# A decoder layer in which the projection stage is split otherwise among the engines and the DMA order of the first batches changes

**Profile.** One profiled execution on the slowest core, in us unless ns is written; L12 is line 12 of the kernel. 1 busy time (PEld: TensorE's weight loads), 2 busy tenths in 40 slices (PEclk: granted clock), 3 DMA queues, 4 the chain that ended last, 5 costly groups with the idle time before them and its releaser, 6 DMA issues.

```text
span 598.6 us, 11817 instructions
## 1 busy us (share of the span) xinstructions
PE 537.9 (90%) x4097; PEld 305.7 (51%) x4097; DVE 448.5 (75%) x1284; ACT 329.1 (55%) x665; POOL 166.0 (28%) x331
## 2 busy tenths in 40 slices
PE   4875999974988999999999999988999999999993
PEld 3753676653665555455554554554544544544441
DVE  2988998864788988788888888663676776776754
ACT  2542577654665878778777877874343242332220
POOL 3544556643664443222323223210000000000000
PEclk9987899998899999999999999997999999999998
DMA  8888868878523315324152457204314413414310
GB/s 187 206 180 153 222 226 189 180 169 171 168 77 64 62 43 109 84 64 97 51 119 57 89 97 126 64 9 136 125 35 131 143 48 124 145 36 142 127 36 18
DMA packets 51502, 67.44 MB, mean 113 GB/s; under 512 B 6450, under 2 KB 39386, under 8 KB 48730
## 3 DMA queue, kind: packets, MB, share of 16 engines
q1 hardware_dynamic: 50178, 66.09, 44.9%
q10 hardware_dynamic: 1264, 0.59, 0.4%
HBM read 55.39 MB, written 11.27 MB: 111 GB/s over the span
## 4 chain that ended last, share of the span: by engine, by line
PE 43%; issue 30%; DMA 11%; DVE 9%; POOL 3%; ACT 2%; SPq 1%; POOLq 0%; DVEq 0%; ACTq 0%
PE banks L853 12%; PE banks L815 11%; PE banks L832 10%; DMA qc_d<-qc_parts 9%; DMA qks_d<-kc_region 2%; DVE row_max L1368 2%; PE banks L882 1%; PE banks L864 1%; DMA kc_region<-in_ctx 1%; PE banks L1047 1%; PE banks L871 1%; ACT p_region L1149 1%; PE banks L835 1%; DVE kc_region L1326 1%; DVE ln_stats L1338 1%
## 5 line engine op out<-in xcount | busy, mean ns | idle before, releaser
L1149 ACT ACTIVATE p_region<-banks 128x512 f32<-128x512 f32 (+1 forms) x384 | 197.4, 563 | 71.8 <-PE banks L835 37.0
L1368 DVE TENSOR_REDUCE row_max<-banks 128x1 f32<-128x512 f32 x256 | 158.2, 681 | 22.5 <-PE banks L815 22.3
L815 PE MATMUL banks<-kc_region,q_region 96*128 96x512 bf16 x256 | 97.5, 382 | 6.4 <-DVE row_max L1368 5.4
L1363 DVE CUSTOM_DVE_ANT_0 banks<-banks,mask_qk 128x256 f32<-128x256 f32 (+1 forms) x256 | 83.4, 388 | 23.4 <-PE banks L815 22.9
L832 PE MATMUL banks<-q_region,kc_region 128*128 128x256 bf16 x512 | 97.1, 274 | 0.8 <-ACT p_region L1149 0.5
L1251 ACT ACTIVATE kc_region<-banks 128x512 f32<-128x512 f32 x64 | 38.2, 597 | 103.0 <-PE banks L1047 102.5
L1557 DVE TENSOR_TENSOR kc_region<-kc_region,banks 128x512 f32<-128x512 f32 x64 | 43.9, 686 | 43.3 <-PE banks L1052 29.6
L853 PE MATMUL banks<-p_region,v_cross 128*18 128x256 f32 x1024 | 68.4, 386 | 0.0
L832 PEld LDWEIGHTS banks<-q_region,kc_region 128*128 128x128 bf16 x512 | 49.1, 99 | 35.0 <-ACT p_region L1149 6.1
L1035 PE MATMUL banks<-kc_region,ks_region 128*128 128x512 f32 x128 | 65.2, 593 | 0.0
L815 PE MATMUL banks<-ks_region,q_region 96*128 96x256 bf16 (+1 forms) x256 | 44.9, 263 | 18.2 <-issue 13.9
(11 more groups left out here) (157 smaller groups left out, 819.8 us busy)
## 6 DMA issues: line engine op xcount, KB each, us to landing
kc_region<-wt_d SPq DMA_DIRECT2D x128, 128.0 KB, 2.9
kc_region<-kc_d SPq DMA_DIRECT2D x24, 384.0 KB
q_region<-qks_d SPq DMA_DIRECT2D x72, 64.0 KB
ks_region<-qks_d SPq DMA_DIRECT2D x24, 192.0 KB
q_region<-qc_d SPq DMA_DIRECT2D x72, 64.0 KB
qks_d<-kc_region SPq DMA_DIRECT2D x16, 192.0 KB, 5.6
kc_region<-in_k_plain SPq DMA_DIRECT2D x3, 896.0 KB
kc_d<-prep_region SPq DMA_DIRECT2D x6, 384.0 KB, 8.6
```

What stands on the lines that cost most here:

```text
L815: mm = nc.tensor.matmul(bank[:, at:at + keys], q_stack[0:KMAX, n, h, j * P:(j + 1) * P], k_stack[0:KMAX, n, h, k0:k0 + keys], start=True, ...
L1149: nc.scalar.activation(probs[k.name][:, g % 2, h % G, at:at + size], pass2_bank(x, fill)[:, 0:size], ACT.Exp).then_inc(s.p_ready, 1)
L1363: red = nc.vector.tensor_tensor_reduce(out=scores, in0=scores, in1=mask_qk[:].rearrange("p n k -> p (n k)")[:, 0:keys], scale=-1.0, scalar ...
L1368: red = nc.vector.tensor_reduce(row_max[:, j, h:h + 1], pass1_bank(x, fill)[:, at:at + keys], AX_X, ALU.max, negate=True)
```

**Old kernel.**

- median of 3 runs: 597.54 us (595.11 to 600.21)
- the profiled execution: 600.35 us, span 598.6 us
- TensorE (PE) busy: 537.9 us, 90%
- VectorE (DVE) busy: 448.5 us, 75%
- ScalarE (ACT) busy: 329.1 us, 55%
- GpSimd (POOL) busy: 166.0 us, 28%
- DMA: 67.44 MB, mean 113 GB/s
- chain that ended last: PE 43%, issue 30%, DMA 11%, DVE 9%

**Task.**

```python
qkv = x @ W_qkv; q, k, v = split(qkv)
attn = softmax(q @ k.T * scale + alibi, masked)          # self attention
x = layernorm(x + (attn @ v) @ W_out)
Q, K, V = x @ Wq + bq, ctx @ Wk + bk, ctx @ Wv + bv
x = layernorm(x + (softmax(Q @ K.T * scale) @ V) @ Wo + bo)
scores = softmax(x @ classifier.T)                       # 32 experts and 8 that pass x on, 6 of them taken
x = layernorm(x + sum_e w_e * (silu(x @ Wg_e.T) * (x @ Wu_e.T)) @ Wd_e.T + zero_w * x)
```

**Modification.** In the projection stage the fp32 copies of the projected values (`qkc`) are gone: VectorE subtracts the high part directly from the PSUM bank. The copy of the turned context goes from VectorE to ScalarE, and so does the middle part of the cross keys, which ScalarE makes one batch later. Queries and cross keys have semaphores of their own, and five part buffers take the place of three. SyncE stores the key parts of batches 6, 7, 0 and 1 in step 0, of 2 and 3 in step 1, of 4 and 5 in step 2 (before: all eight in step 0). The constant rows of the cross key stacks are loaded in steps 3 to 5 (before: 2 to 4), and the keys of the cross batches 0 to 2, which were loaded in steps 2 to 4, are loaded like all others two steps ahead, in steps 6 to 8. In the last cross batch the turns of expert weights and the routing begin one turn earlier.

```diff
@@ -41,7 +41,7 @@
 PASS1_BANKS, PASS2_BANKS = (0, 1, 5), (2, 3, 4)
 KMAX = SEL0
 LEAD = 3 * G
-FFN_T = 6
+FFN_T = 5
 NBUF = 3
 SCALE = 1.0 / float(np.sqrt(np.float32(HD)))
 EPS = 1e-5
@@ -60,7 +60,7 @@
 N_RAW = 7
 W_BUFS = 8
 N_QK_STORES = 2
-PART_BUFS = 3
+PART_BUFS = 5
 N_STACK = TERMS + PARTS
 N_CONST = 3
 PADE = 32
@@ -189,9 +189,8 @@
         c_in = [prep_kc(NCT * D).rearrange("p (n d) -> p n d", n=NCT) for _ in range(B)]
         x_t = [prep_early(S) for _ in range(2)]
         c_t = [prep_early(SC) for _ in range(2)]
-        WQKC = 2 * S + SC
-        qkc = [prep_early(WQKC) for _ in range(2)]
-        rest = [prep_kc(WQKC) for _ in range(2)]
+        qk_rest = [prep_early(2 * S) for _ in range(2)]
+        kc_rest = [prep_early(SC) for _ in range(2)]
         w_qkv, w_q, w_k = prep_early(3 * D), prep_early(D), prep_early(D)
         qk_parts = [prep_kc(PARTS * S).bitcast(BF16).rearrange("p (a t) -> p a t", a=PARTS) for _ in range(PART_BUFS)]
         kc_parts = [carve(PARTS * SC // 2).bitcast(BF16).rearrange("p (a t) -> p a t", a=PARTS)
@@ -278,7 +277,8 @@
         xt_ready, ct_ready = sem("xt_ready"), sem("ct_ready")
         qk_full, ck_full, v_full, cv_full = sem("qk_full"), sem("ck_full"), sem("v_full"), sem("cv_full")
         qk_read, ck_read, v_read, cv_read = sem("qk_read"), sem("ck_read"), sem("v_read"), sem("cv_read")
-        split_step, rest_ready, split_done = sem("split_step"), sem("rest_ready"), sem("split_done")
+        qk_high, qk_low, qk_split = sem("qk_high"), sem("qk_low"), sem("qk_split")
+        ck_high, ck_low, ck_split = sem("ck_high"), sem("ck_low"), sem("ck_split")
         qk_stored = [sem(f"qk_stored{n}") for n in range(PART_BUFS)]
         kc_stored = sem("kc_stored")
 
@@ -417,13 +417,13 @@
 
             def store_qk(b):
 
-                sp.wait_ge(split_done, 2 * b + 1)
+                sp.wait_ge(qk_split, b + 1)
                 for k in range(2):
                     sp.dma_start(qks_d[b, k].rearrange("a p t -> p a t"), qk_parts[b % PART_BUFS][:, :, k * S:(k + 1) * S])\
                         .then_inc(qk_stored[b % PART_BUFS], 16)
 
             def store_kc(b):
-                sp.wait_ge(split_done, 2 * b + 2)
+                sp.wait_ge(ck_split, b + 1)
                 sp.dma_start(kc_d[b].rearrange("a p t -> p a t"), kc_parts[b]).then_inc(kc_stored, 16)
 
             row = lambda name: a[name].rearrange("(o n) -> o n", o=1)
@@ -508,7 +508,7 @@
                 sp.dma_start(qc_d[f].rearrange("a p t -> p a t"), qc_parts[:]).then_inc(s.qc_stored, 16)
 
             def load_ffn_small():
-                for s, n in ((split_done, 2 * B), (qk_full, B), (ck_full, B), (v_full, B), (cv_full, B), (kc_stored, 16 * B)):
+                for s, n in ((ck_split, B), (qk_split, B), (qk_full, B), (ck_full, B), (v_full, B), (cv_full, B), (kc_stored, 16 * B)):
                     sp.wait_ge(s, n)
                 sp.dma_start(wc_raw, a["L0_ffn_classifier_weight"]).then_inc(raw_loaded, 16)
                 sp.dma_start(ebias, row("L0_ffn_e_score_correction_bias").broadcast_to([P, ET])).then_inc(raw_loaded, 16)
@@ -537,23 +537,20 @@
 
             def during(i, fin, far, gone):
 
-                if i == 0:
-                    for b in range(B):
-                        store_kc(b)
-                elif far:
-                    if far.kind.masked or far.b >= NBUF:
-                        load_keys(far)
-                    load_queries(far, range(TERMS))
+                if i and far:
+                    load_keys(far)
                 if gone and gone.kind.masked:
                     store_query(gone)
-                if 2 <= i < 2 + NBUF:
-                    if i == 2:
+                if i and far:
+                    load_queries(far, range(TERMS))
+                for b in {0: (6, 7, 0, 1), 1: (2, 3), 2: (4, 5)}.get(i, ()):
+                    store_kc(b)
+                if NBUF <= i < 2 * NBUF:
+                    if i == NBUF:
                         sp.wait_ge(kc_stored, 16 * B)
                         for n in range(PART_BUFS):
                             sp.wait_ge(qk_stored[n], 16 * N_QK_STORES * len(range(n, B, PART_BUFS)))
-                    early = Batch(CROSS, i - 2)
-                    load_plain(early.n)
-                    load_keys(early)
+                    load_plain((B + i - NBUF) % NBUF)
                 if i == B - 2:
                     load_ffn_small()
                 if i == 2 * B - 2:
@@ -714,11 +711,15 @@
                             pool.wait_ge(max_put, nxt.maxima_put(0))
                         repeat_max(nxt, 1)
 
+            def last_part(part, rest, low, split, b):
+                pool.wait_ge(low, b + 1)
+                nc.gpsimd.tensor_tensor(part[:, 2], rest[b % 2], part[:, 1], ALU.subtract).then_inc(split, 1)
+
             for b in range(B):
-                for i, part in enumerate((qk_parts[b % PART_BUFS], kc_parts[b])):
-                    pool.wait_ge(rest_ready, 2 * b + i + 1)
-                    nc.gpsimd.tensor_tensor(part[:, 2], rest[b % 2][:, i * 2 * S:(i + 1) * 2 * S], part[:, 1], ALU.subtract)\
-                        .then_inc(split_done, 1)
+                last_part(qk_parts[b % PART_BUFS], qk_rest, qk_low, qk_split, b)
+                if b:
+                    last_part(kc_parts[b - 1], kc_rest, ck_low, ck_split, b - 1)
+            last_part(kc_parts[B - 1], kc_rest, ck_low, ck_split, B - 1)
 
             pool.wait_ge(const_made, N_CONST)
             pool.wait_ge(w_loaded, 16 * N_LATER)
@@ -1000,12 +1001,12 @@
                         if t >= FFN_T:
                             for item in ffn_items(t):
                                 turn_ffn(item)
-                        if t == 6:
+                        if t == 5:
                             turn_x2(0)
-                        elif t == 7:
+                        elif t == 6:
                             pe.wait_ge(wt_read[0], 1)
                             logits(0)
-                        elif t == 13:
+                        elif t == 12:
                             turn_weights(0)
 
             first = Batch(SELF, 0)
@@ -1099,25 +1100,35 @@
                 act.wait_ge(x_turned, b + 1)
                 nc.scalar.copy(x_t[u], banks[:, 0, 0:S]).then_inc(xt_ready, 1)
 
+            def copy_c(b, u):
+                act.wait_ge(c_turned, b + 1)
+                nc.scalar.copy(c_t[u], banks[:, 1, :]).then_inc(ct_ready, 1)
+
+            def middle_keys(b):
+
+                act.wait_ge(ck_read, b + 1)
+                nc.scalar.copy(kc_parts[b][:, 1], kc_rest[b % 2]).then_inc(ck_low, 1)
+
             def prepare(b, u, uses):
                 part = qk_parts[b % PART_BUFS]
                 if not is_batch(b, B - 1):
                     copy_x(b + 1, (u + 1) % 2)
                 act.wait_ge(qk_full, b + 1)
-                after(act, split_step, 2 * b - 3)
                 after(act, qk_stored[b % PART_BUFS], 16 * N_QK_STORES * (b // PART_BUFS))
-                nc.scalar.copy(part[:, 0], banks[:, 2, :])
-                nc.scalar.copy(qkc[u][:, 0:2 * S], banks[:, 2, :]).then_inc(qk_read, 1)
+                nc.scalar.copy(part[:, 0], banks[:, 2, :]).then_inc(qk_high, 1)
+                if not is_batch(b, B - 1):
+                    copy_c(b + 1, (u + 1) % 2)
                 act.wait_ge(ck_full, b + 1)
                 if is_batch(b, 0):
                     act.wait_ge(proj_loaded, 16 * N_PROJ)
-                after(act, split_step, 2 * b - 2)
-                nc.scalar.activation(kc_parts[b][:, 0], banks[:, 3, :], ACT.Identity, bias=bk_col[:])
-                nc.scalar.activation(qkc[u][:, 2 * S:WQKC], banks[:, 3, :], ACT.Identity, bias=bk_col[:])\
-                    .then_inc(ck_read, 1)
+                nc.scalar.activation(kc_parts[b][:, 0], banks[:, 3, :], ACT.Identity, bias=bk_col[:]).then_inc(ck_high, 1)
+                if b:
+                    middle_keys(b - 1)
 
             copy_x(0, 0)
+            copy_c(0, 0)
             pairs_of_batches(prepare)
+            middle_keys(B - 1)
             nc.scalar.mul(bq_col[:], bq_raw[:], SCALE).then_inc(sems["self"].qc_ready, 1)
             act.wait_ge(const_made, N_CONST)
 
@@ -1222,11 +1233,11 @@
                             for item in ffn_items(t):
                                 if item % 2:
                                     copy_ffn(item)
-                        if t == 6:
+                        if t == 5:
                             copy_x2(0)
-                        elif t == 8:
+                        elif t == 7:
                             exp_logits(0)
-                        elif t == 13:
+                        elif t == 12:
                             copy_weights(0)
                         elif t == 15:
                             nc.scalar.activation(silu_g[0][:, 0:1], neg_half[:, 0:1], ACT.Silu).then_inc(silu_loaded, 1)
@@ -1287,29 +1298,26 @@
             permute(wck_by_dim, w_k, 1.0)
             dve.wait_ge(ones_made, 2)
 
```

(46 more changed lines are left out.)

**Predicted.** The prediction took VectorE, then TensorE, to bound the projection, and stores behind bulk key loads to stall the self attention: 597.5 - 8 - 7 - 2 = 580.5 us, given as 581 us, range 572 to 590 us.

**After the run.** Change in run time: -3.8%.

The changed kernel took 577.57 us (median of 4 runs, 574.26 to 579.05) beside 598.88 us of the kernel before (4 runs): the ratio is 0.9615 with a 95% interval of 0.9568 to 0.9663, 23 us less by this ratio (the two medians are 21.3 us apart). The profiled execution took 579.05 us, with a span of 577.2 us (before: 598.6).

The account below looks back on a forecast made before the run.

Parts of the forecast that it names:

- 8 us for the projection: Projection up to 55 us: VectorE sheds 13 to 14 us, TensorE limits next, about a fifth of roughly 38 us goes.
- 7 us for the self attention: Self attention, 110 to 150 us: TensorE 8.6 us short of nine tenths busy; moving 3.5 MB of key loads returns 7 us.
- 2 us for the clock and smaller waits: Counted beside the self attention's 7 us: 2 us back for the clock and for smaller waits.
- Five part buffers: Projection: they remove ScalarE's wait for a store, 10.2 us in the chain of waits, counted within the 8 us.
- The strongest way to the other side: First three cross batches: late key loads stall each by some 8 us, eating both gains, 600 us; 0.03 slower by over 1%.
- the stores of cross queries: Self attention: the chain of waits lies on these stores, up to 21 us, behind three bulk loads of cross keys.

**Why the prediction was right, and where its steps were off.**

The forecast was 581 us (572 to 590) and the kernel took 577.57 us. It named the two places where most of the gain lay. Its terms were off in size, and a third gain was left out: it counted 8 us for the projection, 7 us for the self attention and 2 us for the clock and smaller waits, 17 us together; between marks in the profiled executions 3.4, 14.0 and, in the last cross batch, 4.0 us went, 21.4 us together. That one term was too high while the others were too low or missing brought the sum closer than the terms were, and that part is luck.

**The main cause is the order of the transfers.** The kernel before loaded the keys of the first three cross batches, 3.5 MB, in the third to fifth of the sixteen attention steps, where the loads for the next self batches then stood behind them; TensorE stood still for up to 6.45 us before a score matmul, and four self steps took 75.1 us together. With the DMA order alone put into the kernel before, these four took 61.2 us and the kernel 14.6 us less (ratio 0.9758). With the early keys alone put back into the changed kernel the four took 80.9 us and the whole gain was gone (ratio to before 0.9980).

**The self attention was forecast to give 7 us, with 2 more for the clock and smaller waits, and gave 14.** The mechanism, that the early key loads stall it and moving them frees it, was right, and the size was off. The forecast took the busy time that TensorE lacked from 110 to 150 us, 8.6 us, and discounted it. That reading is low. At a lower granted clock TensorE counts as busy for less work: from 150 to 160 us, at 0.79, it was busy 9.49 us for 110 matmuls before, and 9.33 us for 130 at 1.00 after. And the stall reached beyond 150 us. The count of matmuls says more, 345 in these 40 us before and 481 after, and at the rate of after the missing 136 are 11 us (136 / 481 x 40); the time between like points of the steps (75.13 against 61.16 us) has it all.

**The projection was forecast to give 8 us. It ended 10.5 us earlier, and most of that was given back.** As the forecast said, VectorE lost the copy and the cast, and TensorE became the limit (9.96 of 10 us busy from 30 to 40 us). But SyncE issued the loads of the third self batch only 3.5 us earlier, at 55.8 instead of 59.3 us, and TensorE then waited 4.25 us in front of the matmul that needs them. In the changed kernel 3.4 of the 10.5 us were left after three self steps. With only the experts' turns put back (a kernel that is the same up to there) 6.3 us were left, so the share varies from run to run. Alone the projection stage was worth 7.0 us (ratio 0.9883).

**Five part buffers were to take away ScalarE's wait for a store of parts, within the 8 us.** They shortened it from 6.7 to 3.1 us. With three buffers in the changed kernel it was 7.9 us and the first score matmul came 6.8 us later, but the kernel took 580.32 us (ratio 0.9651, beside 0.9615 with five), and the intervals overlap. That the buffers are worth anything at the end is not shown.

**The last cross batch was left out.** The change turns the expert weights and routes one to two turns earlier, which the forecast did not price. With that alone put back, the way from the seventh cross batch to the experts took 26.3 instead of 23.3 us. TensorE waited 3.03 instead of 2.08 us for the routing, and the granted clock fell to a mean of 0.72 in the 6 us behind it instead of staying at 1.00. The gain hangs on the clock: in another kernel with the early turns the wait was 2.07 us, the clock fell all the same, and this way took 24.9 us. In the time of the whole kernel the part is not clear of the noise.

**The strongest way to the other side did not happen.** It was that cross keys loaded only two steps ahead would stall the first cross batches. From the seventh self batch to the seventh cross batch the kernel took 201.04 us before and 201.05 us after. Its price was also added up wrongly: three stalls of 8 us on top of 580.5 us are 604.5 us, and not 600.

**How the stall reached TensorE was read from the wrong rows.** The forecast pointed at the stores of cross queries in the chain of waits. With a second buffer for these, in the kernel before, GpSimd waited for none of them, and the kernel took 598.41 us beside 600.87 us (ratio 0.9964, interval up to 1.0005), with TensorE still for 6.43 us at the same matmul. The late stores were another effect of the same bulk loads; what counted was the loads of the next self batch. The forecast of 581 us didn't hang on this, as it removed the bulk loads and not the wait.

The parts alone, 7.0 and 14.6 us from the ratios and 3.0 us from the traces, add to 24.6 us, where the whole change gave 23.0 us. So they add up nearly, within their intervals; by the medians the first two are 8.9 and 16.3 us and the whole 21.3 us, so how far the parts overlap is open.

**What to carry to other kernels.**

Where one engine issues all transfers, what matters of a bulk load is what stands behind it: move loads that have slack behind those that are needed next, before adding buffers or shortening a stage. A long DMA in the chain of waits may be another victim of the same queue and not the path; look for the time that the bottleneck engine stands still and ask which transfer ended that. Price a stall by the time between like points of the steps, and not by the missing busy share, and check a lead won in one stage at the next stages' marks.

**What the runs showed of the hardware.**

- The issue itself does not always take the same time: nine loads of 64 KB took SyncE 3.0 us at 105.6 us, 5.1 us at 121.3 us and 5.8 us at 143.0 us in the kernel before, and 10.6 us in the changed kernel with the early keys put back. The long ones lie where the bulk key loads had delayed everything; that the full queues are the reason is likely, but nothing here tried it.
- Nearly the same pause of TensorE had different consequences for the clock. After 2.08 us the granted clock stayed at 1.00 (the changed kernel, and the same with three part buffers); after 2.07 us it fell to a mean of 0.78 in the 7.8 us behind (the changed kernel with the early keys put back); after 3.03 us it fell in all four kernels in which the stretch behind it was read, to means of 0.59 to 0.73. What decides between them was not tried.
- The same cast from fp32 to bf16 of 128x512 took 1.27 us (x6; the other two 1.26 us) on VectorE in the kernel before and 0.63 us on ScalarE after; the cast of the query parts on VectorE took 0.43 us before and after the change. A slow one began while GpSimd was at a subtraction and ended 0.3 us behind it (18.20 to 19.47 us, GpSimd 17.65 to 19.19 us), and a fast one ran with GpSimd idle (17.14 to 17.57 us). That the one held up the other fits these times, and was not isolated.
